# Local stage taken sequence by sequence, with the second sequence's norm cut in three

## The edit

Tiles are stored and worked on by sequence: the units of a layer go through the four tiles of the first sequence, then through the four of the second. A pair of units (m), which shares one MLP, is now two neighbouring tiles of one sequence. The second sequence's norm is first needed by the fifth unit; its 14 steps are cut into steps 0 and 1 ahead of the loop, and steps 2 to 7, 8 to 12 and 13 (which writes H) in iteration K = 1. The tokens of the first two units are turned and split ahead of the loop, GpSimd takes the first unit's query product ahead of its key product, and the unread matmuls are 4, 3 and 4 in iteration 0 (5, 18, 2, 5 were there; the last 4 stay) and 3 (4) in iteration 1. That is 34 in iteration 0 before and 11 after.

```diff
-    xs = H[:, NB - 1::NB, :]
+    xs = H[:, NT:NB * NT, :]
...
-            ins = nc.vector.tensor_scalar(H[:, j * NB + b, :], X[:, b * NT + j, :], norm.mv[:, j, 0:1],
+            ins = nc.vector.tensor_scalar(H[:, b * NT + j, :], X[:, b * NT + j, :], norm.mv[:, j, 0:1],
...
     def unit(n):
-        return n // TILES, n % TILES // NB, n % NB
+        return n // TILES, n % NT, n % TILES // NT
...
         @block.gpsimd
...
+                if K < 0:
+                    cosine_queries(0)
                 cosine_keys(2 * K + 2)
...
-                cosine_queries(2 * K + 2)
+                if K >= 0:
+                    cosine_queries(2 * K + 2)
...
         @block.tensor
...
             def turn_tokens(n):
...
-                elif s == NB - 1:
+                elif s:
                     pe.wait_ge(norm.done, NB * NORM_STEPS)
...
-                    pe.wait_ge(v_moved[(n - NB) % 4], moved(n - NB))
+                    pe.wait_ge(v_moved[(n - 1) % 4], moved(n - 1))
...
+            turn_tokens(0)
+            turn_tokens(1)
             for K in PAIRS:
...
                 if K == 1:
-                    keep_busy(4)
+                    keep_busy(3)
...
-                turn_tokens(2 * K)
-                if K == 0:
-                    keep_busy(5)
+                if K:
+                    turn_tokens(2 * K)
                 project_values(2 * K - 1)
...
                 project_keys(2 * K)
                 if K == 0:
-                    keep_busy(18)
+                    keep_busy(4)
...
-                turn_tokens(2 * K + 1)
-                if K == 0:
-                    keep_busy(2)
+                if K:
+                    turn_tokens(2 * K + 1)
                 project_out(2 * K - 3)
                 project_values(2 * K)
                 if K == 0:
-                    keep_busy(5)
+                    keep_busy(3)
...
         @block.scalar
...
+            take_tokens(0)
+            take_tokens(1)
...
         @block.vector
...
+            def normalise_second(a, z):
+
+                for i in range(a, z):
+                    stack_norm(nc, dve, norm, X, H, NB - 1, i)
+
             split(0)
-
-            for i in range(NORM_STEPS):
-                stack_norm(nc, dve, norm, X, H, NB - 1, i)
+            split(1)
+            normalise_second(0, 2)
...
                 invert_norms(2 * K - 2, 7)
+                if K == 1:
+                    normalise_second(2, 8)
                 sine_queries(2 * K - 1)
...
                 invert_norms(2 * K - 1, 4)
+                if K == 1:
+                    normalise_second(8, NORM_STEPS - 1)
                 bias(2 * K - 2, 0)
...
                 invert_norms(2 * K, 3)
+                if K == 1:
+                    normalise_second(NORM_STEPS - 1, NORM_STEPS)
```

More of the change, by code:

```diff
@@ L875, in shifted @@
     def shifted(m):
-        return 16 * sum(NB * shifts(NB * i) for i in range(m % 2, m + 1, 2))
+        return 16 * sum(shifts(NB * i) + shifts(NB * i + 1) for i in range(m % 2, m + 1, 2))
     def rooted_pair(n):
@@ L912, in shift_tokens @@
                 if j + 1 < NT:
-                    sp.dma_start(XH[0:1, t + NB, HF:D], H[P - 1:P, t, HF:D]).then_inc(done, 16)
+                    sp.dma_start(XH[0:1, t + 1, HF:D], H[P - 1:P, t, HF:D]).then_inc(done, 16)
             def store(m):
@@ L918, in store @@
                 sp.wait_ge(mlp_added, m + 1)
-                j = m % NT
-                sp.dma_start(out_dram[:, j::NT, :], X[:, j::NT, :]).then_inc(stored, 16)
+                t = NB * m % TILES
+                sp.dma_start(out_dram[:, t:t + NB, :], X[:, t:t + NB, :]).then_inc(stored, 16)
             for K in PAIRS:
@@ L995, in add_input @@
                 pool.wait_ge(h_added, NB * (m + 1))
-                t, j = NB * m % TILES, m % NT
-                nc.gpsimd.tensor_tensor(X[:, j::NT, :], X[:, j::NT, :], H[:, t:t + NB, :], ALU.add).then_inc(summed, 1)
+                t = NB * m % TILES
+                nc.gpsimd.tensor_tensor(X[:, t:t + NB, :], X[:, t:t + NB, :], H[:, t:t + NB, :], ALU.add).then_inc(summed, 1)
             for K in PAIRS:
@@ L1400, in _ @@
                 exponential(2 * K - 3, 1)
-                take_tokens(2 * K)
+                if K:
+                    take_tokens(2 * K)
                 take_values(2 * K - 1)
@@ L1410, in _ @@
                 exponential(2 * K - 2, 1)
-                take_tokens(2 * K + 1)
+                if K:
+                    take_tokens(2 * K + 1)
                 take_values(2 * K)
@@ L1423, in _ @@
                     .then_inc(zeroed_tokens, 1)
-            nc.vector.memset(XH[0:1, 0:NB, HF:D], 0.0).then_inc(zeroed_tokens, 1)
+            nc.vector.memset(XH[0:1, 0::NT, HF:D], 0.0).then_inc(zeroed_tokens, 1)
             nc.vector.memset(ss[:], 1e-24).then_inc(floors_set, 1)
@@ L1429, in split_tokens @@
             def split_tokens(n):
-                if not 0 < n < U:
+                if not 1 < n < U:
                     return
@@ L1570, in statistics @@
                 dve.wait_ge(xh_moved[m % 2], shifted(m))
-                if m % NT:
+                if m % 2:
                     dve.wait_ge(xh_moved[(m - 1) % 2], shifted(m - 1))
@@ L1614, in add_mlp @@
                     dve.wait_ge(summed, m - M // DEPTH + 1)
-                    mine = X[:, m % NT::NT, :]
+                    mine = X[:, t:t + NB, :]
                 nc.vector.tensor_tensor(mine, x_ps[:, 0:NB * D].rearrange("p (i d) -> p i d", i=NB), mine,
                                         ALU.add).then_inc(mlp_added, 1)
+            def normalise_second(a, z):
+                for i in range(a, z):
+                    stack_norm(nc, dve, norm, X, H, NB - 1, i)
             split(0)
-            for i in range(NORM_STEPS):
-                stack_norm(nc, dve, norm, X, H, NB - 1, i)
+            split(1)
+            normalise_second(0, 2)
             dve.wait_ge(zeroed_tokens, 3)
```

## The computation

```python
x = x + _L0_attn_ref(_layernorm(x), gamma, beta, Wq, Wk, Wv, Wo)          # global stage
x = x + _L0_ffn_ref(_layernorm(x), wqkv, q_scale, ..., w1, b1, w2, b2)    # local stage

def _layer(x, ...):                       # twice in the local stage
    h = shift_token(x)                    # second half of the features, one token back
    q, k, v = split(h @ wqkv)
    q, k = rotary_xpos(l2norm(q) * qs, l2norm(k) * ksc)
    o = local_attention(q, k, v)          # a block of 64 tokens sees itself and the one before
    x = x + o @ wo
    h = shift_token(x)
    h = (h - mu) / jnp.sqrt(var + 1e-05) * lg + lb
    a, g = split(h @ w1 + b1)
    return x + (a * gelu(g)) @ w2 + b2
```

## The kernel as it stood

| | |
|---|---|
| time, median of 3 runs | 465.6 us (465.32 to 468.8) |
| the profiled execution's own time | 463.82 us |
| its span (slowest core, core 7) | 462.0 us |
| spans of the eight cores | 459.1 to 462.0 us |
| busy: PE / DVE / ACT / POOL | 89% / 77% / 66% / 34% |
| chain that ended last: DVE / PE / ACT / issue | 21% / 10% / 5% / 5% |
| mean granted TensorE clock, core 7 | 0.978 |

### Profiler output for the unedited kernel

One profiled execution on the slowest core, in us unless ns is written; L12 is line 12 of the kernel. 1 busy time (PEld: TensorE's weight loads), 2 busy tenths in 40 slices (PEclk: granted clock), 3 DMA queues, 4 the chain that ended last, 5 costly groups with the idle time before them and its releaser, 6 DMA issues. The chain is left out here.

```text
span 462.0 us, 10033 instructions; the slowest of 8 cores (459.1 to 462.0 us)
## 1 busy us (share of the span) xinstructions
PE 411.7 (89%) x3254; PEld 288.6 (62%) x3254; DVE 354.1 (77%) x1224; ACT 306.9 (66%) x826; POOL 158.9 (34%) x153
## 2 busy tenths in 40 slices
PE   0999899999999999999988968969998999897886
PEld 0456566666666576655575646747777777766664
DVE  4577668877776776688734898879999999998742
ACT  2777678766675865678610466758888988885831
POOL 0920023000000000000002578777878777877220
PEclk9999999999999999999998987889999999998999
DMA  6211322111001110111000111111020202020110
GB/s 182 91 45 37 80 60 61 31 52 45 21 28 47 47 46 3 46 48 46 24 0 25 23 24 26 34 24 42 8 47 2 59 2 59 5 44 4 23 34 24
DMA packets 22019, 17.90 MB, mean 39 GB/s; under 512 B 11300, under 2 KB 16336, under 8 KB 21968
## 3 DMA queue, kind: packets, MB, share of 16 engines
q1 hardware_dynamic: 21968, 17.26, 14.4%
HBM read 11.94 MB, written 0.59 MB: 27 GB/s over the span
## 5 line engine op out<-in xcount | busy, mean ns | idle before, releaser
L584 DVE CUSTOM_DVE_ANT_0 biased<-sc_ps,dist 128x512 f32<-128x512 f32 x128 | 83.8, 683 | 16.9 <-PE sc_ps L307 16.9
L495 ACT ACTIVATE prob<-biased,negmax 128x512 f32<-128x512 f32 x128 | 91.3, 718 | 2.8 <-DVE negmax L584 2.8
L525 ACT ACTIVATE PT<-pt_ps 128x512 f32<-128x512 f32 x64 | 37.9, 592 | 58.8 <-PE pt_ps L323 55.5
L323 PE MATMUL pt_ps<-ident,prob 128*128 128x128 f32 x512 | 68.5, 275 | 2.2 <-DVE PT L632 1.3
L323 PEld LDWEIGHTS pt_ps<-ident,prob 128*128 128x128 f32 x512 | 58.0, 140 | 15.0 <-issue 4.7
L632 DVE COPY PT<-pt_ps 128x512 f32<-128x512 f32 x64 | 44.0, 688 | 27.0 <-PE pt_ps L323 25.2
L933 POOL MEMSET w_kT<- 128x512 f32 x1 | 0.5, 528 | 176.7 <-POOLq L188 176.7
L344 PE MATMUL o_ps<-PT,V 128*64 128x512 f32 x256 | 59.9, 601 | 1.1 <-DVE PT L632 0.8
L1358 ACT ACTIVATE w_prob<-w_biased,w_negmax 128x128 f32<-128x128 f32 x128 | 49.8, 395 | 16.0 <-DVE w_negmax L1468 15.9
L988 POOL TENSOR_TENSOR w_prob<-w_prob,w_rinv 128x512 f32<-128x512 f32 x32 | 36.2, 1133 | 40.6 <-DVE w_rinv L1477 40.6
L344 PEld LDWEIGHTS o_ps<-PT,V 128*64 128x64 f32 x256 | 16.4, 136 | 32.5 <-issue 21.0
(11 more groups left out here) (178 smaller groups left out, 996.7 us busy)
## 6 DMA issues: line engine op xcount, KB each, us to landing
Rs<-r_rows SPq DMA_DIRECT2D x32, 128.0 KB, 2.9
w_V_even<-w_V SPq DMA_DIRECT2D x28, 128.0 KB, 2.3
r_rows<-rinvT SPq DMA_DIRECT2D x64, 1.0 KB
l_rope<-in_c_rope_dram SPq DMA_DIRECT2D x2, 512.0 KB, 4.3
xnT<-in_L_ffn_wqkv_dram SPq DMA_DIRECT2D x3, 256.0 KB, 3.3
spare_third<-in_L_ffn_wqkv_dram SPq DMA_DIRECT2D x3, 256.0 KB, 3.3
l_w<-in_L_ffn_w_dram SPq DMA_DIRECT2D x2, 341.0 KB
X<-in_x_dram SPq DMA_DIRECT2D x2, 256.0 KB, 3.6
```

The costliest lines, as they stand in the source:

```text
L323: ins = nc.tensor.transpose(pt_ps[:, h, q * P:(q + 1) * P], prob[:, g % 2, NT * h + q, k * P:(k + 1) * P], ident[:])
L495: nc.scalar.activation(prob[:, g % 2, i, :], biased[:, n % BIASED, :], ACT.Exp, bias=negmax[:, n % 16:n % 16 + 1], scale=-1.0, accum_out=s ...
L525: nc.scalar.activation(PT[:, 0, n % PTN, :], pt_ps[:, 0, :], ACT.Copy).then_inc(pt_copied[0], 1)
L584: nc.vector.tensor_tensor_reduce(out=biased[:, n % BIASED, :], in0=sc_ps[:, n % SC_BANKS, :], in1=dist[:, c:c + S], scale=slope(head), sca ...
```

## Forecast, written ahead of the run

VectorE ends last at the local stage's start and is busy 59.10 of 60.00 us later. Off 2.7 and 0.6 us, on 2.2 and 1.1, absorbed 0.6 and 0.8: 1.4 us shorter, 464.2 us, range 461.2 to 467.2.

## Timing with the edit

New time over old: 1.0072, so slower.

The changed kernel took 468.62 us (median of 19 runs, 467.01 to 472.89), the kernel before 465.38 us in the same runs; the ratio is 1.0072, with a 95% interval from 1.0049 to 1.0095.

What follows compares the result with a forecast made beforehand.

Steps and rivals of the forecast that it cites:

- The start of the local stage: First unit's sine product, no longer behind the second sequence's norm, starts at about 256.0 instead of 258.66 us: 2.7 us gained.
- the second tile's split: Second token tile's split, estimated at 0.6 us, moves ahead of the norm's first parts and no longer delays its unit's queries.
- The price of the small steps: Eleven small norm steps return in iteration 1 at 0.2 us each, about 2.2 us, less what falls into a 0.59 us wait.
- The price of the writes: The four writes of H, back in iteration 1, cost 1.1 to 3.1 us, with 1.1 us in the sum.
- later waits: VectorE's waits after the moved norm steps absorb part of their cost, 0.8 us as an estimate.
- The strongest way to the other side: First units: 23 fewer unread products lower TensorE's clock, projections run at half speed, H writes take 3.1 us; end 467.5 us.
- The order by sequence: A unit's neighbour in time becomes its neighbour in sequence; no wait gets longer, as earlier values and keys are ready.

## Afterwards

### Why the prediction was wrong

It forecast 464.2 us, 1.4 us less than before, in a range up to 467.2 us; measured were 468.6 us, 0.7% more than the kernel before. The main cause is that VectorE's norm steps were moved beside work of GpSimd, which holds them: with two waits that keep GpSimd quiet during them, and nothing else changed, the local stage took 209.3 us, like the 209.2 us before, and not 213.7 us, and the kernel took 1.0018 of the time before (0.9966 to 1.0070). Places in the stage are counted from VectorE's first instruction of it, medians of the eight cores.

- **The start of the local stage.** The prediction took 2.7 us off the first unit's sine product, since the second sequence's norm no longer stands ahead of it. It was 3.6 us (at 4.6 us of the stage instead of 8.2). That the second tile's split moves ahead too held as well. This step was right, and its gain sized too small.
- **The price of the small steps: the step that failed.** Eleven small steps were priced at the 0.2 us of their spacing before, 2.2 us in all. The five later ones cost 1.0 us. The six ahead of the second unit's sine product took 3.8 us and not 1.2 us: GpSimd scales the first unit's queries and takes two cosine products just then, and three steps on 128x4 elements were held for 0.89, 1.19 and 1.19 us. The trace before had the hint: the four writes of H, the normalised tokens, took 3.08 us there beside GpSimd. The prediction named it, but as a matter of the writes alone, and its rows show one core, on which the small steps ran free; on four other cores two of them took 1.15 and 1.21 us. With these small steps moved to where GpSimd rests, and the writes left held, the last addition of an MLP pair came at 207.3 us of the stage instead of 211.0 us: 3.7 us of the loss of 4.5 us. That move took away 2.6 us of hold from ahead of the sine product, and the steps' own 1.2 us with it.
- **The price of the writes.** It was given as 1.1 to 3.1 us, with 1.1 us in the sum; they took 3.78 to 3.80 us on all eight cores, beside three products in a row. Of this excess little reached the end. When the writes alone were moved they took 1.1 us, and the last addition came only 0.3 us earlier, since the fourth unit's sine product then waited 1.24 us for ScalarE's copy. That later waits take in a part, as the prediction said, was right; it had put 0.8 us for them, and of the 4.6 us that the changed kernel was behind at the second unit's keys they took in 1.7 us.
- **The clock.** The strongest way to the other side was the lost unread products, with a lower clock and held writes, at 467.5 us. The held writes came, and the clock did fall: over the stage's first 20 us it was granted 0.74 of its full level (median of the cores), where the kernel before had 0.92 to 1.00. But it was 0.74 too in the run in which GpSimd waits, and there the loss was gone. With 17 more unread products in TensorE's idle time it rose to 0.85, and the last addition moved by 0.1 us (by 0.9 us on cores 4 to 7, and by 1.5 us on the one core whose clock stood at its full 2.4 GHz level for these 20 us). So the clock isn't the main cause; that it costs about 1 us is not ruled out.
- **The order by sequence.** That no wait gets longer by it did not hold to the letter: the first pair's statistics waited 3.2 us for the shifted tokens and not 2.0 us. What the order costs by itself was not measured. With the order and the fewer unread products kept and all twelve later steps where GpSimd rests, the kernel took 0.9985 of the time before (0.9942 to 1.0029): together they cost about what the change gains elsewhere.

A word on that last number: even with the norm's steps free of hold, the change brought nothing that these runs can tell from zero. The change moves the twelve later steps and removes none of them. Ahead of the loop they had taken 5.3 us (253.36 to 258.63 us on core 7), some 2.0 us of it hold; where GpSimd rests they take 3.3 us. Of the 2.0 us between the two, 1.2 us is still there at the fourth unit's sine product and 0.6 us at the first pair's statistics, behind the longer wait; at the last addition the kernels are level. So something in the rest of the change, the order, the lower clock or both, takes back these 2.0 us. The run that would tell how the kernel before does without its own 2.0 us of hold was not made.

Left open: why the wait for the shifted tokens grew. In the kernel with more unread products it was 2.45 us with the same order, so it isn't tied to the order alone. Nor was the last 0.6 us taken apart, which the changed kernel lost from the fourth pair's statistics on.

### What to carry to other kernels

Before moving a VectorE instruction, look at what GpSimd does at the place where it will land, not only at whether VectorE has room there. An instruction that takes 0.16 us alone cost up to 1.21 us beside GpSimd's products, and a chain of them pays one product after another. Look at it on all cores: in the kernel before, the same hold fell on the writes on four cores and on small steps on the other four. A wait that keeps GpSimd quiet, here for 1.77 and 1.47 us, can be the cheapest mend, if GpSimd isn't what is waited for; here it brought the kernel back to the time before, and no further. And the worth of such a hold depends on what stands behind it: 2.7 us of hold on the writes cost 0.3 us in one surrounding and 0.8 us in another.

### What the hardware showed beyond that

- A held instruction is on record as busy. The changed kernel's VectorE was busy for 357.8 us, the one before for 354.1 us, with the same 1224 instructions; the 3.7 us between them are longer durations and no added work. With GpSimd kept quiet beside the norm's steps, VectorE of the same core was busy for 353.5 us.
- GpSimd gets its turn between two held instructions: four writes of about 0.27 us each needed 3.79 us beside three products of 1.27 us, and none of the three products got longer by it. The Trainium skill's "SBUF — State Buffer", section "Who interferes with whom", says that whichever engine issues first has the ports for the whole instruction and the other is fully blocked. The alternation in these rows fits. Which was first can't be read from them in every case: the second write is on record from 284.29 us, 0.07 us ahead of the product beside it, and yet ends 0.09 us after it.
- It also goes the other way: in the run in which GpSimd waits, a cosine product of GpSimd took 1.71 us and not 1.28 us where VectorE's key scaling stood beside it, and that scaling took 1.73 us instead of 0.70 us (core 3).
